# A fourth store buffer in the first pair sweep, and scores made symmetric by transposes in the second

## The chip, the cores and the metric

The kernel runs on one core of a Trainium2 chip. The metric is device time in microseconds (us) from launch to end, the median of several runs. Engines are called PE (TensorE), DVE (VectorE), ACT (ScalarE), POOL (GpSimd) and SP (SyncE, which here only issues DMAs).

## What is computed

Four graph layers run one after the other over 32 graphs of 256 nodes with 128 features each, in float32. Each layer normalises its input over the features, applies ReLU, and adds its output to the residual x. Layer 0 averages over neighbours, layer 1 is a graph attention with four heads, layer 3 a dot-product attention. Layer 2 is the costly one; it works on all pairs of nodes:

```python
D = jnp.abs(x[:, :, None, :] - x[:, None, :, :])
h = jnp.einsum('bijc,oc->bijo', D, W1) + b1        # 128 -> 64 channels for each pair
m = jnp.mean(h, axis=(0, 1, 2)); v = jnp.mean((h - m) ** 2, axis=(0, 1, 2))
h = _leaky((h - m) / jnp.sqrt(v + EPS) * g1 + be1)
s = jnp.einsum('bijo,uo->biju', h, W2)[..., 0] + b2[0]
s = jnp.where(A_init > 0, s, NEG)
A = jax.nn.softmax(s, axis=-1)
y = jnp.einsum('bij,bjc->bic', A, x)               # then a linear layer, a norm over the batch, leaky, a linear layer
```

The mean and the variance of h run over every pair of every graph. So the pairs are swept twice: once for the statistics, once for the scores.

## The kernel before

D is symmetric in i and j, so only half of the pairs is worked on: node i with the 128 nodes after it, around a ring of 256. One graph is cut into 16 **steps**; a step covers 16 nodes with 128 partners each, a tile of 128 channels by 2048 pairs.

**The first sweep** (`first_pass` on four engines) goes through 32 graphs of 16 steps. For each step POOL (line 586, steps in `POOL_AT`) or DVE (line 1376, steps in `DVE_AT`) makes differences in one of eight ring buffers, ACT takes the magnitude in place (line 735), PE multiplies by W1 (line 1029) into one of three PSUM lanes, and DVE takes the statistics (line 1389), three steps behind. 13 of the 16 steps are kept: their product is copied out of PSUM to one of three store buffers `OUTGOING` and written to the DRAM tensor `kept` by SP (line 444). ACT makes 11 of these copies (line 746), three steps behind its magnitudes; DVE makes those of steps 1 and 9 (line 1394), right behind their statistics. A copy first waits until the earlier store from its buffer has landed (`wait_stored`); which buffer a kept step uses is the table

```python
STORE_SLOT = (0, 1, 2, 0, 1, 2, 0, 1, 2, 0, 1, 2, 1)
```

whose entries stand for the steps 0, 1, 2, 4, 5, 6, 7, 9, 10, 11, 12, 14 and 15. The last entry is buffer 1 and so is the second: step 15 of one graph and step 1 of the next follow each other in the same buffer. DVE works its list in order, so what stands behind a waiting copy waits too: after the copy of step 1 that is the difference tile of step 5, which ACT's magnitude of step 5 needs.

**The second sweep** (`second_pass`) makes the scores. The 13 kept steps come back from DRAM into ten buffers (line 469); the steps 3, 8 and 13 (`MADE_AT`) are made anew (DVE line 1478, ACT line 758, PE line 1013, ACT line 767, DVE line 1489). The leaky step is split in two for twelve of the kept steps: PE adds a product of the stored values with WLIN and one of their rectified part with WREL (line 1069, two terms of four matmuls each). Six of these are rectified by DVE (line 1485) and six by ACT (line 776). The made steps and the kept step 14 (`LEAKY_KEPT`) take the full form instead: scale and shift on ACT (lines 767 and 773), leaky on DVE (line 1489), and one term on PE.

The finished half of the scores of a graph is then spread to a full symmetric matrix while the next graph's steps run; these are the `tail` functions, whose places are steps of the next sweep. At step 1 ACT moves the scores out of PSUM (line 802); POOL writes them skewed to the DRAM tensor `skew` in two DMAs (lines 607 and 608) and reads them back as `U` (line 612). At step 10 PE adds U and its transpose into a PSUM bank: four blocks, each a product of the identity with one block of U and a product of another block of U with the identity (lines 1108 and 1109). At step 12 DVE adds the mask (line 1531) and takes the row maximum (line 1533); ACT's exponentials follow at step 14 (line 806), and in the sweep after, normalisation (line 1516), four transposes (line 1088) and the product with x.

All orders are written out by hand, and each engine runs its list in order. `U`, the bank `PS[0]` and the mask buffer exist once. A rectified part goes to one of four buffers, and `wait_rect_free` waits until the step that used the buffer before has been scored. `fold`, a 128 by 128 constant that PE uses once between the sweeps (line 1036), is made at the start by POOL (lines 492 and 498) and lies in columns 7168 to 7295 of YG.

Of the kernel before, what the change touches and what calls it, by code (L numbers as in the profile page):

```python
# [12 lines left out]
P = 128  # L13
B = 32
# [25 lines left out]
MADE = len(MADE_AT)  # L40
STORE_SLOT = (0, 1, 2, 0, 1, 2, 0, 1, 2, 0, 1, 2, 1)
STORE_SLOTS = 3
COPY_ON_DVE = (1, 9)
# [95 lines left out]
def build(nc, x, adj, w_msg, w_upd, bias0, w_l1, b_l1, a_l1, w1, b1, g1, be1, w2, b2, wg, bg, gg, beg, wt, bt, out):  # L139
# [4 lines left out]
    with ExitStack() as ctx:  # L144
# [136 lines left out]
        pstep = sem("pstep")  # L281
        ln_ready = sem("ln_ready")
# [28 lines left out]
        s_out = sem("s_out"); skewed = sem("skewed"); zeroed = sem("zeroed"); u_in = sem("u_in")  # L311
        full_b = sem("full_b"); mask_b = sem("mask_b"); max_b = sem("max_b"); exp_b = sem("exp_b"); rec_b = sem("rec_b")
        norm_b = sem("norm_b"); tr_b = sem("tr_b"); trc_b = sem("trc_b"); 
# [53 lines left out]
        def wait_rect_free(eng, b, k):  # L367

            r = RECT_AT.index(k) - RECT_SLOTS
            if r >= 0:  # L370
                eng.wait_ge(score_b, b * STEPS + RECT_AT[r] + 1)
            elif has(b - 1):
                eng.wait_ge(score_b, (b - 1) * STEPS + RECT_AT[r] + 1)

# [115 lines left out]
        def _(pool):  # L490
            pool.memset(ident[:, :], 0.0).then_inc(const_made, 1)
            pool.memset(fold[:, :], 0.0).then_inc(const_made, 1)
            pool.wait_ge(const_made, 2)
# [3 lines left out]
            for n, off in enumerate((0, MID, -MID)):  # L497
                pool.affine_select(out=fold[:, :], in_=fold[:, :], compare_op=ALU.not_equal, fill=1.0,
                                   base=off, pattern=[[-1, P]], channel_multiplier=1).then_inc(const_made, 1)
                pool.wait_ge(const_made, 4 + n)  # L500
# [4 lines left out]
            pool.wait_ge(const_made, 9)  # L505
            links = [0]
# [20 lines left out]
            def input_norm(i):  # L527

                g = slice(i * (B // X_LOADS) * T, (i + 1) * (B // X_LOADS) * T)
                wide = B // X_LOADS * T  # L530
                root, half = X0[:, 3, g], CONST[:, 1, 0:1].broadcast_to([P, wide])
                pool.wait_ge(x_var, i + 1)
                link(pool.tensor_tensor(root, X0[:, 2, g], half, ALU.pow))
                link(pool.tensor_tensor(X0[:, 4, g], root, root, ALU.mult))
                link(pool.tensor_tensor(X0[:, 4, g], X0[:, 4, g], X0[:, 2, g], ALU.mult))
                link(pool.tensor_scalar(X0[:, 4, g], X0[:, 4, g], -0.5, 1.5, ALU.mult, ALU.add))
                link(pool.tensor_tensor(RSTD[:, g], root, X0[:, 4, g], ALU.mult))
                link(pool.tensor_tensor(X0[:, 4, g], X0[:, 0, g], RSTD[:, g], ALU.mult))
                pool.tensor_scalar(NBIAS[:, g], X0[:, 4, g], -0.5, 0.0, ALU.mult, ALU.add).then_inc(x_norm, 1)

# [41 lines left out]
            for b in range(B):  # L582
                for k in POOL_AT:
# [18 lines left out]
            for b in range(B):  # L602
# [16 lines left out]
        def _(act):  # L619
# [32 lines left out]
            def front(n, u):  # L652
# [9 lines left out]
                if has(n):  # L662

                    if isinstance(n, int) and n in (0, B // X_LOADS):
                        act.wait_ge(x_norm, X_LOADS if n else 1)
                    wait(act, t0, n - 1)
                    normalised(H[:, u, :, :], n, h0)
# [101 lines left out]
            def from_kept(pair, u, k):  # L769

                wait_loaded(act, pair, u, k)
                if k == LEAKY_KEPT:
                    act.activation(K[slot_of(u, k)], K[slot_of(u, k)], ACT.Identity, bias=SHIFT1, scale=SCALE1).then_inc(affine_kept, 1)
# [4 lines left out]
            def second_pass(pair, u):  # L778
                for k in range(STEPS):
# [6 lines left out]
                    p, v, at = after(pair, u, RECT_LEAD, k)  # L786
                    if has(p * 2 + v) and (at in RECT_ON_ACT or at == LEAKY_KEPT):
                        from_kept(p, v, at)
# [43 lines left out]
            root(3)  # L832
            act.wait_ge(ln_ready, 1)

# [28 lines left out]
        def _(pe):  # L863
            pe.wait_ge(const_made, 7)
            pe.wait_ge(par_loaded, 16 * len(params))
# [169 lines left out]
            pe.wait_ge(vstep, 1)  # L1035
            pe.matmul(PS[0][:, 0:2], fold[:, :], small[:, 0:2], start=True, stop=True).then_inc(pstep, 1)
            pe.wait_ge(vstep, 2)
# [9 lines left out]
            def score_matmuls(b, u, k):  # L1047
# [4 lines left out]
                if k in MADE_AT:  # L1052
                    q = MADE_AT.index(k)
                    pe.wait_ge(leaky_made, b * MADE + q + 1)
                    terms = [(W2P, MADE_OUT[(u + q) % 2])]
                elif k == LEAKY_KEPT:
                    pe.wait_ge(leaky_kept, b + 1)
                    terms = [(W2P, K[slot_of(u, k)])]
# [23 lines left out]
            def pe_tail(b, k):  # L1082
# [84 lines left out]
        def _(dve):  # L1167
# [16 lines left out]
            def ln_finish(n_root, n_ln):  # L1184
# [9 lines left out]
                chain(dve.reciprocal(RSTD[:, :], VA))  # L1194
                dve.scalar_tensor_tensor(NBIAS[:, :], MS[:, :], -0.5, RSTD[:, :], ALU.mult, ALU.mult).then_inc(ln_ready, 1)

# [71 lines left out]
            def front(n, u):  # L1268
# [66 lines left out]
                if has(n - 1):  # L1335

                    dve.wait_ge(deg0, n)
                    dve.reciprocal(DEG[:, w, 1, :], DEG[:, w, 0, :]).then_inc(rdeg0, 1)
                if has(n - 5):
                    row_maximum(n - 5, w, 1)  # L1340
                if has(n - 1):

                    dve.wait_ge(rdeg0, n)
                    dve.wait_ge(zub0, n)
# [118 lines left out]
            by_step = ident[:, :].rearrange("p (a k) -> p a k", k=SPAN)  # L1463
            for i, k in enumerate(MADE_AT + (LEAKY_KEPT,)):
                chain(dve.tensor_reduce(sm[:, 32 + i:33 + i], by_step[:, :, k], AX_X, ALU.add))
            chain(dve.tensor_reduce(sm[:, 28:29], sm[:, 32:32 + MADE + 1], AX_X, ALU.add))
            chain(dve.tensor_scalar(sm[:, 28:29], sm[:, 28:29], -1.0, 1.0, ALU.mult, ALU.add))
# [40 lines left out]
            def dve_tail(b, k):  # L1508
# [18 lines left out]
                if k == MASK_AT:  # L1527
# [104 lines left out]
```

## Time and profile before

| | us |
|---|---|
| median of 3 runs (2824.78 to 2826.58) | 2824.9 |
| the profiled execution | 2825.4 |
| its span, first to last instruction | 2823.6 |
| first sweep, about 502 to 1827 of the span | 1325 |
| second sweep, about 1837 to 2655 | 818 |

Over the whole span DVE is busy 83%, ACT 80%, PE 78% and POOL 55%. These shares mix stages with different limits; what bounds each sweep is read from the busy times of its own stretch, and then from which wait ends last inside one graph. In the timeline a row's first number is its start, the second its duration, and the bracket at the end how long the engine had been idle before and what released it. Rows of one engine can overlap by about a tenth of a microsecond, so the time that an instruction costs in a chain is read from start to start.

### The profile page before, as it was taken

Reading aid. Unit: us, or ns where it says so; the run is one execution under the profiler, and the core shown is the slowest. Engines: PE = TensorE matmul, PEld = TensorE weight load, DVE = VectorE, ACT = ScalarE, POOL = GpSimd, SP = SyncE. Lnnn points to the kernel's source line nnn. Section 1 sums busy time; section 2 is a strip of 40 time slices with the busy share of each in tenths; the row PEclk is TensorE's granted clock in tenths of the full one; section 3 lists DMA queues with packets and bytes.
Section 4 is the critical chain, followed back from the end, with each engine's and each line's share of the span. In section 5 each row is a group of like instructions: output and inputs, shape, how many; then the busy total and the mean of one; then the engine's idle time right before and its main releaser. Section 6 shows DMA issues by size and latency. Waiting matters only on the chain.

```text
span 2823.6 us, 52799 instructions
## 1 busy us (share of the span) xinstructions
PE 2200.1 (78%) x16456; PEld 1020.5 (36%) x16456; DVE 2350.1 (83%) x3695; ACT 2269.3 (80%) x2600; POOL 1565.5 (55%) x1226
## 2 busy tenths in 40 slices
PE   3777776677777777777777777689989999998677
PEld 3666665212222111111212222134444444444466
DVE  5999997798898889889888988877777777777566
ACT  2777775789999999999999999877777777777366
POOL 4466665978988888898889888511111111111000
PEclk8999998889999999999999999999999999999689
DMA  3001000434444344444444444488887878788201
GB/s 96 25 28 34 28 21 14 177 148 165 171 163 171 162 170 165 166 168 165 170 163 171 163 171 163 185 319 290 306 308 286 326 286 320 280 295 319 97 21 39
DMA packets 157712, 488.29 MB, mean 173 GB/s; under 512 B 19024, under 2 KB 44688, under 8 KB 157392
## 3 DMA queue, kind: packets, MB, share of 16 engines
q1 hardware_dynamic: 148832, 469.82, 44.0%
q0 software_dynamic: 6224, 17.03, 1.7%
q10 hardware_dynamic: 2592, 0.66, 0.1%
q8 instruction: 31, 0.51, 0.1%
q14 instruction: 33, 0.27, 0.0%
HBM read 252.32 MB, written 235.13 MB: 173 GB/s over the span
## 4 chain that ended last, share of the span: by engine, by line
issue 25%; ACT 23%; PE 21%; DVE 21%; DMA 7%; POOL 2%; ACTq 1%; DVEq 1%; SPq 0%; POOLq 0%
ACT ARENA L735 12%; PE PSUM L1069 7%; ACT YG L746 6%; DVE SM L1389 5%; PE PSUM L1013 4%; DMA STATS<-skew 4%; DVE ARENA L1238 3%; ACT YG L735 3%; DMA ARENA<-kept 2%; DVE YG L1376 2%; DVE YG L1297 2%; PE PSUM L1029 2%; DVE ARENA L1376 1%; PE PSUM L1138 1%; DVE mx L1252 1%
## 5 line engine op out<-in xcount | busy, mean ns | idle before, releaser
L586 POOL TENSOR_TENSOR ARENA<-HT 128x2048 f32<-128x2048 f32 x256 | 921.6, 3627 | 85.0 <-PE PSUM L1029 84.7
L1029 PE MATMUL PSUM<-ARENA,W1T 128*64 128x512 f32 x3072 | 750.3, 620 | 274.6 <-ACT YG L746 266.6
L735 ACT ACTIVATE ARENA<-ARENA 128x2048 f32<-128x2048 f32 x384 | 729.4, 1933 | 76.0 <-DVE ARENA L1376 69.7
L1389 DVE BATCH_NORM_STATS2 SM<-PSUM 128x6 f32<-128x512 f32 x1024 | 649.4, 686 | 53.3 <-PE PSUM L1029 47.6
L1029 PEld LDWEIGHTS PSUM<-ARENA,W1T 128*64 128x64 f32 x3072 | 194.3, 138 | 812.0 <-issue 681.8
L746 ACT ACTIVATE YG<-PSUM 128x1024 f32<-128x1024 f32 x352 | 365.0, 1037 | 1.9 <-DVE SM L1389 1.7
L1029 PE MATMUL PSUM<-YG,W1T 128*64 128x512 f32 x1024 | 250.5, 616 | 62.4 <-ACT YG L746 62.4
L607 POOL DMA_DIRECT2D skew<-HT x32 | 17.7, 552 | 505.9 <-ACT HT L802 489.2
L1376 DVE TENSOR_TENSOR ARENA<-HT,PSUM 128x2048 f32<-128x2048 f32 x128 | 291.2, 2275 | 0.0
L586 POOL TENSOR_TENSOR YG<-HT 128x2048 f32<-128x2048 f32 x64 | 231.7, 3620 | 69.8 <-PE PSUM L1029 68.0
L776 ACT ACTIVATE MN<-ARENA,PC 128x1024 f32<-128x1024 f32 x144 | 164.5, 1144 | 122.5 <-DMA ARENA<-kept 67.6
L735 ACT ACTIVATE YG<-YG 128x2048 f32<-128x2048 f32 x128 | 244.8, 1922 | 0.0
L1069 PE MATMUL PSUM<-MN,WREL 128*32 128x256 f32 x3072 | 237.4, 381 | 0.0
L1478 DVE TENSOR_TENSOR ARENA<-HT 128x2048 f32 (+1 forms) x96 | 220.8, 2301 | 0.0
L1489 DVE SCALAR_TENSOR_TENSOR ARENA<-ARENA 128x1024 f32<-128x1024 f32 x128 | 156.1, 1220 | 60.0 <-ACT ARENA L767 59.6
L1013 PE MATMUL PSUM<-ARENA,W1T 128*64 128x512 f32 x768 | 187.7, 610 | 9.1 <-ACT ARENA L758 9.1
L758 ACT ACTIVATE ARENA<-ARENA 128x2048 f32<-128x2048 f32 x96 | 182.5, 1901 | 9.8 <-DVE ARENA L1478 9.8
L767 ACT ACTIVATE ARENA<-PSUM,PC 128x1024 f32<-128x1024 f32 x96 | 115.3, 1201 | 78.2 <-PE PSUM L1013 77.7
L1069 PE MATMUL PSUM<-ARENA,WLIN 128*32 128x256 f32 x2048 | 160.9, 386 | 0.0
L1029 PEld LDWEIGHTS PSUM<-YG,W1T 128*64 128x64 f32 x1024 | 70.9, 143 | 248.5 <-issue 226.2
L1394 DVE COPY YG<-PSUM 128x1024 f32<-128x1024 f32 x64 | 77.8, 1216 | 83.6 <-DMA kept<-YG 83.6
L1376 DVE TENSOR_TENSOR YG<-HT,PSUM 128x2048 f32<-128x2048 f32 x64 | 145.3, 2271 | 0.0
(242 smaller groups left out, 3726.5 us busy)
## 6 DMA issues: line engine op xcount, KB each, us to landing
kept<-YG SPq DMA_DIRECT2D x416, 512.0 KB, 2.6
ARENA<-kept SPq DMA_DIRECT2D x288, 512.0 KB, 5.4
MN<-kept SPq DMA_DIRECT2D x128, 512.0 KB, 7.7
ARENA<-in_adj_dram SPq DMA_DIRECT2D x32, 256.0 KB, 2.7
STATS<-skew POOLq DMA_DIRECT2D x32, 256.0 KB, 3.3
resid<-YG SPq DMA_DIRECT2D x32, 128.0 KB, 1.7
masks<-MN SPq DMA_DIRECT2D x1, 4096.0 KB, 11.2
H<-masks SPq DMA_DIRECT2D x32, 128.0 KB, 6.1
```

The costliest lines, as they stand in the source:

```text
L586: pool.tensor_tensor(pairs(PD[k % RING]), ahead(b, k), here(b, k), ALU.subtract).then_inc(diff_pool, 1)
L735: act.activation(PD[k % RING], PD[k % RING], ACT.Abs).then_inc(abs_a, 1)
L746: act.activation(OUTGOING[STORE_SLOT[m]], lane(phase, k), ACT.Copy).then_inc(copied_act, 1)
L758: act.activation(MD[(u + q) % 2], MD[(u + q) % 2], ACT.Abs).then_inc(abs_b, 1)
L776: act.activation(rect_of(k), K[slot_of(u, k)], ACT.Relu, bias=SHIFTA).then_inc(rect_act, 1)
L1013: ins = pe.matmul(channels[half * MID:(half + 1) * MID, c * 512:(c + 1) * 512], W1T[:, :], split[:, 2 * c:2 * c + 2, half, :], start=True, ...
L1029: ins = pe.matmul(lane(phase, k)[half * MID:(half + 1) * MID, c * 512:(c + 1) * 512], W1T[:, :], split[:, 2 * c:2 * c + 2, half, :], start ...
L1069: ins = pe.matmul(SCORE[u][g * ROWS:(g + 1) * ROWS, :], weights[:, at:at + ROWS], moving[:, g * N:(g + 1) * N], start=k == 0 and i == 0, s ...
L1376: dve.tensor_tensor(pairs(PD[k % RING]), ahead(b, k), here_in_psum(k), ALU.subtract).then_inc(diff_dve, 1)
L1389: ins = dve.bn_stats(BNS[:, k * 12 + i * 6:k * 12 + i * 6 + 6], lane(phase, k)[:, i * 512:(i + 1) * 512])
L1478: dve.tensor_tensor(pairs(MD[(u + q) % 2]), ahead(b, MADE_AT[q]), here(b, MADE_AT[q]), ALU.subtract).then_inc(diff_b, 1)
L1489: dve.scalar_tensor_tensor(out, out, LEAK, out, ALU.mult, ALU.max).then_inc(ready, 1)
```

## The change

Four things are edited. (1) There is a fourth store buffer, in columns 7168 to 8191 of YG, and the table of buffers changes, so that no two neighbours in the order share one, also from one graph to the next: step 15 now uses buffer 2 and step 1 of the next graph buffer 1, which step 11 used last. (2) `fold`, whose place that was, moves to `H[:, 0, 0, :]` and is made by POOL after its last difference of the first sweep. (3) At step 10 of the second sweep PE makes only the four transposes, and DVE adds U itself behind the mask with three more additions (256, 128 and 128 columns); the next read of `skew` into U waits for these. (4) Step 9 joins step 14 in the full leaky form: ACT scales and shifts it in its place, DVE makes it leaky in its list at step 8, and PE has one term for it. Eleven steps are left to be rectified, so that the four buffers no longer fall on the same steps in each graph. Besides, three semaphores are merged into others.

```diff
-STORE_SLOT = (0, 1, 2, 0, 1, 2, 0, 1, 2, 0, 1, 2, 1)
-STORE_SLOTS = 3
+STORE_SLOT = (0, 1, 2, 3, 0, 1, 2, 3, 0, 1, 2, 3, 2)
+STORE_SLOTS = 4
...
-RECT_ON_ACT = (1, 4, 6, 9, 12, 15)
-LEAKY_KEPT = 14
+RECT_ON_ACT = (1, 4, 6, 12, 15)
+LEAKY_KEPT = (9, 14)
...
-        fold = YG[:, 7168:7168 + P]
+        fold = H[:, 0, 0, :]
...
             elif has(b - 1):
-                eng.wait_ge(score_b, (b - 1) * STEPS + RECT_AT[r] + 1)
+                before = max(i for i in range(len(RECT_AT)) if i % RECT_SLOTS == r)
+                eng.wait_ge(score_b, (b - 1) * STEPS + RECT_AT[before] + 1)
...
-                wait(pool, full_b, b)
+                wait(pool, own_b, b)
                 pool.dma_start(U[:, :, :], skew[:, :, :].rearrange("t p j -> p t j")).then_inc(u_in, 16)
...
-                    for i, (own, other) in enumerate(blocks):
-                        dst = PS[0][:, i * P:(i + 1) * P]
-                        pe.matmul(dst, ident[:, :], own, start=True, stop=False)
-                        ins = pe.matmul(dst, other, ident[:, :], start=False, stop=True)
+                    for i, other in enumerate((U[:, 0, 0:P], U[:, 1, P:N], U[:, 0, P:N], U[:, 1, 0:P])):
+                        ins = pe.transpose(PS[0][:, i * P:(i + 1) * P], other, ident[:, :])
                     ins.then_inc(full_b, 1)
...
-                    if k == LEAKY_KEPT - 1:
-                        dve.wait_ge(affine_kept, pair * 2 + (u + 1))
-                        leaky(K[slot_of(u, LEAKY_KEPT)], leaky_kept)
+                    if k + 1 in LEAKY_KEPT:
+                        dve.wait_ge(affine_kept, (pair * 2 + u) * len(LEAKY_KEPT) + LEAKY_KEPT.index(k + 1) + 1)
+                        leaky(K[slot_of(u, k + 1)], leaky_kept)
...
                     dve.tensor_tensor(SM[:, 0, :], PS[0][:, :], MNB, ALU.add).then_inc(mask_b, 1)
                     dve.wait_ge(mask_b, b + 1)
+                    dve.tensor_tensor(SM[:, 0, 0:N], SM[:, 0, 0:N], U[:, 0, :], ALU.add)
+                    dve.tensor_tensor(SM[:, 0, N + P:2 * N], SM[:, 0, N + P:2 * N], U[:, 1, 0:P], ALU.add)
+                    dve.tensor_tensor(SM[:, 0, N:N + P], SM[:, 0, N:N + P], U[:, 1, P:N], ALU.add).then_inc(own_b, 1)
+                    dve.wait_ge(own_b, b + 1)
```

Two places show what stands where. The first is PE's list in the second sweep, from the pair product of step 13 to the symmetric scores at step 10 (MN and ARENA hold the kept steps, STATS holds U); before:

```order
L1013 MATMUL PSUM<-ARENA,W1T 64x512 x4
L1069 MATMUL PSUM<-ARENA,WLIN 32x256 x4
L1069 MATMUL PSUM<-MN,WREL 32x256 x4
L1069 MATMUL PSUM<-ARENA,WLIN 32x256 x4
L1069 MATMUL PSUM<-MN,WREL 32x256 x4
L1108 MATMUL PSUM<-STATS,ident 128x128
L1109 MATMUL PSUM<-ident,STATS 128x128
```

and now:

```order
L1015 MATMUL PSUM<-ARENA,W1T 64x512 x4
L1072 MATMUL PSUM<-ARENA,W2P 32x256 x4
L1072 MATMUL PSUM<-ARENA,WLIN 32x256 x4
L1072 MATMUL PSUM<-MN,WREL 32x256 x4
L1108 MATMUL PSUM<-ident,STATS 128x128 x4
```

Step 9 has lost one of its two terms, and the pair of products of lines 1108 and 1109, which stands there four times before, has become four transposes.

The second is DVE's list over the same stretch, from the rectified steps 10 and 11 (line 1485) over the difference tile of step 3 and the leaky of step 13 to mask, maximum and the leaky of step 14 (SM are the scores of a graph); before:

```order
L1485 TENSOR_SCALAR MN<-ARENA,PC 128x1024 x2
L1478 TENSOR_TENSOR ARENA<-HT 128x2x8x128
L1489 SCALAR_TENSOR_TENSOR ARENA<-ARENA 128x1024
L1531 TENSOR_TENSOR SM<-PSUM,H 128x512
L1533 TENSOR_REDUCE mx<-SM 128x2
L1489 SCALAR_TENSOR_TENSOR ARENA<-ARENA 128x1024
```

and now:

```order
L1484 TENSOR_SCALAR MN<-ARENA,PC 128x1024
L1488 SCALAR_TENSOR_TENSOR ARENA<-ARENA 128x1024
L1484 TENSOR_SCALAR MN<-ARENA,PC 128x1024
L1477 TENSOR_TENSOR ARENA<-HT 128x2x8x128
L1488 SCALAR_TENSOR_TENSOR ARENA<-ARENA 128x1024
L1530 TENSOR_TENSOR SM<-PSUM,H 128x512
L1532 TENSOR_TENSOR SM<-SM,STATS 128x256
L1533 TENSOR_TENSOR SM<-SM,STATS 128x128
L1534 TENSOR_TENSOR SM<-SM,STATS 128x128
L1536 TENSOR_REDUCE mx<-SM 128x2
L1488 SCALAR_TENSOR_TENSOR ARENA<-ARENA 128x1024
```

The leaky of step 9 stands between the two rectified steps, and the three additions of U stand between mask and maximum, ahead of the leaky of step 14.

## Rows read from the trace of the kernel before

**Rows 1.** Busy time by stretch: the two sweeps (us, engines, clock, DMA share, GB/s)
```profile
core 0: us, PE busy (x) PEld busy (x) DVE busy (x) ACT busy (x) POOL busy (x), PEclk, DMA share, GB/s
...
560.00:1860.00 1300.00, 967.08 (x4144) 262.79 (x4147) 1163.28 (x1420) 1217.79 (x846) 1094.18 (x305) 0.96 0.42 169
1860.00:2680.00 820.00, 735.04 (x8569) 373.43 (x8562) 597.36 (x700) 583.93 (x619) 125.72 (x160) 0.95 0.79 286
```
**Rows 2.** Waits of DVE and ACT, 496 to 1830: total us, times, longest
```profile
DVE YG L1394 <- DMA kept<-YG: 83.6, 31, 2.8
...
ACT ARENA L735 <- DVE ARENA L1376: 69.7, 32, 15.2
```
**Rows 3.** Timeline of one graph change in the first sweep, DVE and ACT
```profile
726.50 1.07 ACT L746 ACTIVATE YG<-PSUM 128x1024 f32<-128x1024 f32 x1
...
730.11 1.98 ACT L735 ACTIVATE ARENA<-ARENA 128x2048 f32<-128x2048 f32 x1
730.36 1.23 DVE L1394 COPY YG<-PSUM 128x1024 f32<-128x1024 f32 x1 [2.69 <-DMA kept<-YG]
...
731.57 2.28 DVE L1376 TENSOR_TENSOR ARENA<-HT,PSUM 128x2048 f32<-128x2048 f32 x1
...
733.89 1.91 ACT L735 ACTIVATE ARENA<-ARENA 128x2048 f32<-128x2048 f32 x1 [1.80 <-DVE ARENA L1376]
735.70 1.01 ACT L746 ACTIVATE YG<-PSUM 128x1024 f32<-128x1024 f32 x1
...
736.61 3.78 ACT L735 ACTIVATE YG<-YG 128x2048 f32<-128x2048 f32 x2
```
**Rows 4.** Waits of PE, 1840 to 2690
```profile
PE PSUM L1108 <- DMA STATS<-skew: 61.4, 17, 12.0
```
**Rows 5.** Timeline of a second-sweep graph whose U is in time
```profile
2020.27 1.41 DVE L1485 TENSOR_SCALAR MN<-ARENA,PC 128x1024 f32<-128x1024 f32 x2
...
2020.80 1.14 ACT L776 ACTIVATE MN<-ARENA,PC 128x1024 f32<-128x1024 f32 x1
...
2026.22 1.22 DVE L1489 SCALAR_TENSOR_TENSOR ARENA<-ARENA 128x1024 f32<-128x1024 f32 x1 [2.00 <-ACT ARENA L767]
2026.65 0.30 PEld L1108 LDWEIGHTS PSUM<-STATS,ident 128*128 128x128 f32 x2 [0.41 <-issue]
...
2028.63 0.64 PE L1069 MATMUL PSUM<-ARENA,WLIN 128*32 128x256 f32 x8
2028.74 0.69 DVE L1531 TENSOR_TENSOR SM<-PSUM,H 128x512 f32<-128x512 f32 x1 [1.29 <-PE PSUM L1109]
...
2030.07 1.21 DVE L1489 SCALAR_TENSOR_TENSOR ARENA<-ARENA 128x1024 f32<-128x1024 f32 x1
...
2031.33 0.64 PE L1069 MATMUL PSUM<-ARENA,W2P 128*32 128x256 f32 x8 [0.34 <-DVE ARENA L1489]
```
**Rows 6.** Timeline of two second-sweep graphs whose U is late
```profile
2002.89 0.49 PE L1108 MATMUL PSUM<-STATS,ident 128*128 128x128 f32 x2 [2.76 <-DMA STATS<-skew]
...
2008.24 1.04 PE L1069 MATMUL PSUM<-ARENA,W2P 128*32 128x256 f32 x16
...
2299.36 0.49 PE L1108 MATMUL PSUM<-STATS,ident 128*128 128x128 f32 x2 [3.00 <-DMA STATS<-skew]
...
2304.05 0.64 PE L1069 MATMUL PSUM<-ARENA,W2P 128*32 128x256 f32 x8 [0.34 <-DVE ARENA L1489]
```
**Rows 7.** Four transposes and two score terms on PE; an addition of 256 columns on DVE
```profile
2013.81 0.66 PE L1088 MATMUL PSUM<-ident,SM 128*128 128x128 f32 x4
2014.39 0.64 PE L1069 MATMUL PSUM<-ARENA,WLIN 128*32 128x256 f32 x8
2014.85 0.62 PE L1069 MATMUL PSUM<-MN,WREL 128*32 128x256 f32 x8
...
L1323 DVE TENSOR_TENSOR YG<-XR,PSUM 128x256 f32<-128x256 f32 x32 | 13.2, 411 | 11.0 <-PE PSUM L983 11.0
```
**Rows 8.** Busy time by stretch: around a late U, columns as in rows 1
```profile
2000.00:2004.00 4.00, 1.24 (x13) 1.11 (x10) 1.54 (x2) 4.00 (x4) 0.23 (x1) 0.99 1.03 393
2004.00:2008.00 4.00, 4.00 (x37) 2.62 (x39) 2.17 (x3) 0.87 (x2) 0.00 (x0) 0.58 0.97 386
```

More of the change, by code:

```diff
@@ L367, in wait_rect_free @@
         def wait_rect_free(eng, b, k):
-            r = RECT_AT.index(k) - RECT_SLOTS
-            if r >= 0:
-                eng.wait_ge(score_b, b * STEPS + RECT_AT[r] + 1)
+            r = RECT_AT.index(k)
+            if r >= RECT_SLOTS:
+                eng.wait_ge(score_b, b * STEPS + RECT_AT[r - RECT_SLOTS] + 1)
             elif has(b - 1):
-                eng.wait_ge(score_b, (b - 1) * STEPS + RECT_AT[r] + 1)
+                before = max(i for i in range(len(RECT_AT)) if i % RECT_SLOTS == r)
+                eng.wait_ge(score_b, (b - 1) * STEPS + RECT_AT[before] + 1)
         def rect_of(k):
@@ L491, in _ @@
             pool.memset(ident[:, :], 0.0).then_inc(const_made, 1)
-            pool.memset(fold[:, :], 0.0).then_inc(const_made, 1)
-            pool.wait_ge(const_made, 2)
+            pool.wait_ge(const_made, 1)
             pool.affine_select(out=ident[:, :], in_=ident[:, :], compare_op=ALU.not_equal, fill=1.0,
                                base=0, pattern=[[-1, P]], channel_multiplier=1).then_inc(const_made, 1)
[L497 to L500, printed above, removed]
             pool.memset(ones[:, :], 1.0).then_inc(const_made, 1)
@@ L504, in _ @@
             pool.memset(CONST[:, 1, :], -0.5).then_inc(const_made, 1)
-            pool.wait_ge(const_made, 9)
+            pool.wait_ge(const_made, 5)
             links = [0]
@@ L538, in input_norm @@
                 link(pool.tensor_tensor(X0[:, 4, g], X0[:, 0, g], RSTD[:, g], ALU.mult))
-                pool.tensor_scalar(NBIAS[:, g], X0[:, 4, g], -0.5, 0.0, ALU.mult, ALU.add).then_inc(x_norm, 1)
+                pool.tensor_scalar(NBIAS[:, g], X0[:, 4, g], -0.5, 0.0, ALU.mult, ALU.add).then_inc(norm_ready, 1)
             def row_bias(out, bias):
@@ L587, in _ @@
                                        ALU.subtract).then_inc(diff_pool, 1)
+            pool.wait_ge(t0, B)
+            pool.memset(fold, 0.0).then_inc(const_made, 1)
+            for n, off in enumerate((0, MID, -MID)):
+                pool.wait_ge(const_made, n + 6)
+                pool.affine_select(out=fold, in_=fold, compare_op=ALU.not_equal, fill=1.0,
+                                   base=off, pattern=[[-1, P]], channel_multiplier=1).then_inc(const_made, 1)
             def gathered(b):
@@ L664, in front @@
                     if isinstance(n, int) and n in (0, B // X_LOADS):
-                        act.wait_ge(x_norm, X_LOADS if n else 1)
+                        act.wait_ge(norm_ready, X_LOADS if n else 1)
                     wait(act, t0, n - 1)
@@ L771, in from_kept @@
                 wait_loaded(act, pair, u, k)
-                if k == LEAKY_KEPT:
+                if k in LEAKY_KEPT:
                     act.activation(K[slot_of(u, k)], K[slot_of(u, k)], ACT.Identity, bias=SHIFT1, scale=SCALE1).then_inc(affine_kept, 1)
@@ L786, in second_pass @@
                     p, v, at = after(pair, u, RECT_LEAD, k)
-                    if has(p * 2 + v) and (at in RECT_ON_ACT or at == LEAKY_KEPT):
+                    if has(p * 2 + v) and (at in RECT_ON_ACT or at in LEAKY_KEPT):
                         from_kept(p, v, at)
@@ L832, in _ @@
             root(3)
-            act.wait_ge(ln_ready, 1)
+            act.wait_ge(norm_ready, X_LOADS + 1)
             def layer3(n, u):
@@ L863, in _ @@
         def _(pe):
-            pe.wait_ge(const_made, 7)
+            pe.wait_ge(const_made, 3)
             pe.wait_ge(par_loaded, 16 * len(params))
@@ L1035, in _ @@
             pe.wait_ge(vstep, 1)
-            pe.matmul(PS[0][:, 0:2], fold[:, :], small[:, 0:2], start=True, stop=True).then_inc(pstep, 1)
+            pe.wait_ge(const_made, 9)
+            pe.matmul(PS[0][:, 0:2], fold, small[:, 0:2], start=True, stop=True).then_inc(pstep, 1)
             pe.wait_ge(vstep, 2)
@@ L1055, in score_matmuls @@
                     terms = [(W2P, MADE_OUT[(u + q) % 2])]
-                elif k == LEAKY_KEPT:
-                    pe.wait_ge(leaky_kept, b + 1)
+                elif k in LEAKY_KEPT:
+                    pe.wait_ge(leaky_kept, b * len(LEAKY_KEPT) + LEAKY_KEPT.index(k) + 1)
                     terms = [(W2P, K[slot_of(u, k)])]
@@ L1194, in ln_finish @@
                 chain(dve.reciprocal(RSTD[:, :], VA))
-                dve.scalar_tensor_tensor(NBIAS[:, :], MS[:, :], -0.5, RSTD[:, :], ALU.mult, ALU.mult).then_inc(ln_ready, 1)
+                dve.scalar_tensor_tensor(NBIAS[:, :], MS[:, :], -0.5, RSTD[:, :], ALU.mult, ALU.mult).then_inc(norm_ready, 1)
             def input_stats(i):
@@ L1335, in front @@
                 if has(n - 1):
-                    dve.wait_ge(deg0, n)
-                    dve.reciprocal(DEG[:, w, 1, :], DEG[:, w, 0, :]).then_inc(rdeg0, 1)
+                    dve.wait_ge(deg0, 2 * n - 1)
+                    dve.reciprocal(DEG[:, w, 1, :], DEG[:, w, 0, :]).then_inc(deg0, 1)
                 if has(n - 5):
@@ L1341, in front @@
                 if has(n - 1):
-                    dve.wait_ge(rdeg0, n)
+                    dve.wait_ge(deg0, 2 * n)
                     dve.wait_ge(zub0, n)
@@ L1463, in _ @@
             by_step = ident[:, :].rearrange("p (a k) -> p a k", k=SPAN)
-            for i, k in enumerate(MADE_AT + (LEAKY_KEPT,)):
+            for i, k in enumerate(MADE_AT + LEAKY_KEPT):
                 chain(dve.tensor_reduce(sm[:, 32 + i:33 + i], by_step[:, :, k], AX_X, ALU.add))
-            chain(dve.tensor_reduce(sm[:, 28:29], sm[:, 32:32 + MADE + 1], AX_X, ALU.add))
+            chain(dve.tensor_reduce(sm[:, 28:29], sm[:, 32:32 + MADE + len(LEAKY_KEPT)], AX_X, ALU.add))
             chain(dve.tensor_scalar(sm[:, 28:29], sm[:, 28:29], -1.0, 1.0, ALU.mult, ALU.add))
```

9 lines of the change are left out of this document (3 added, 6 removed).

## The prediction, made before the changed kernel ran

> **What bounds the kernel now.** I read the busy times by stretch first. In the first sweep ACT is busy 1218 of 1300 us and DVE 1163; in the second PE is busy 735 of 820, DVE 597 and ACT 584, with the DMA engines at 0.79 [rows 1]. So a wait of ACT costs time in the first sweep, and work of PE costs time in the second, unless something waits ahead of it.
>
> Then the waits. In the first sweep DVE's copy waits 31 times, 83.6 us in all, for a store to land, and ACT's magnitudes wait 32 times, 69.7 us, for a difference tile of DVE [rows 2]. One of these is 15.2 us long and stands once, near the start; the other 31 share 54.5, or 1.76 each. The timeline of one graph joins the two [rows 3]: ACT copies step 15 from 726.50 to 727.57; DVE's copy of step 1, in the same buffer, can only start at 730.36, after 2.69 us of idling; the difference behind it ends at 733.85, and ACT starts on it at 733.89. ACT's own pace is a magnitude per 1.81 us (733.89 to 735.70) and a copy per 0.91 (735.70 to 736.61). From 730.11 the next start was due at 731.92 and came at 733.89: 1.97 us lost per graph.
>
> In the second sweep PE waits 17 times, 61.4 us in all, for U to come back from DRAM [rows 4]: in every other graph. So there are two kinds of graphs, sixteen each, which I cost apart: U in time [rows 5] and U late [rows 6].
>
> **The fourth buffer.** Step 1's copy goes to a buffer whose last store is four kept steps older, so DVE's 2.69 us go. What is late next? The difference would end at 733.85 - 2.69 = 731.16, and ACT is free at 731.92: it is early by 0.76, and ACT runs on. Step 15's copy now follows step 12's in a buffer, three ACT steps later (at least 3 x 1.81 = 5.4 us), while a store takes about 2.8 (727.57 to 730.36) [rows 3]: no new wait. DVE has 1300 - 1163 = 137 us of idle time in the sweep, 84 of them the wait that goes [rows 1, 2], so it can follow ACT closely but not far. Gain: 31 x 1.97 = **61 us**; bounds 54.5 (the recorded idle) and 64 (if ACT also loses its last crumbs).
>
> `fold` moves behind POOL's last difference; POOL runs ahead of ACT there, and PE needs it only after the last statistics. At the start POOL waits for the first load in any case. Both cost nothing. One more small reduction between the sweeps costs some 0.2 us.
>
> **Step 10, PE.** The eight products take 2026.65 to 2028.63, 1.98 us [rows 5]; four transposes take 2013.81 to 2014.39, 0.58 [rows 7]. Saved: 1.40. **Step 9, PE.** A term lasts 2014.39 to 2014.85, some 0.45 [rows 7]. Saved: 0.45. Together 1.85 us a graph, 59 us if PE alone set the time.
>
> **The same two edits on DVE.** The leaky of step 9 is one more instruction of 1.22 us [rows 5]. The additions: one of 256 columns lasts 0.41 where it reads PSUM [rows 7]; the two of 128 lie between half of that and all of it, so 0.82 to 1.23 for the three. I take 0.9, near the lower end, since durations overlap back to back. PE waits for DVE right behind them: the leaky of step 14 already ends 0.34 us too late for PE [rows 5].
>
> *U in time.* DVE first: after the rectified steps 10 and 11 there come a difference and a short statistic, and DVE is done 2.00 us ahead of the leaky of step 13 at 2026.22, that is at 2024.22. The leaky of step 9 now stands between the two rectified steps. Step 10's ends near 2021.0 (two in 1.41 from 2020.27), but ACT's pass over step 9 ends at 2020.80 + 1.23 = 2022.03 (the scale and shift takes a little longer than the 1.14 shown), so DVE waits 1.0 and works 1.22: done at 2026.44, and the leaky of step 13 starts 0.2 later, ending at 2027.65. Mask to leaky of step 14 took 1.33 (2028.74 to 2030.07) and takes 0.9 more, so that leaky starts at 2027.65 + 2.23 = 2029.88 and ends at 2031.1, against 2031.28 before. PE's step 14 starts at 2031.15 instead of 2031.33. PE itself would have been ready 1.85 + 0.34 = 2.2 us earlier: here DVE takes the saving back. Gain 0.2 of 2.2: **16 x 0.2 = 3 us**.
>
> *U late.* PE waits at step 10 whatever it saved before it, so step 9's 0.45 is lost; the DMA engines are full there (share 1.03 and 0.97) [rows 8]. From the start of step 10 to step 14 the trace has two cases [rows 6]: 2299.36 to 2304.05, 4.69 us, and 2002.89 to 2008.24 + 0.43 = 2008.67, 5.78, where the granted clock was 0.58 over four us behind the wait [rows 8], part of it at 1.2 GHz. Now it takes 0.58 for the transposes, 2.23 from the mask to the leaky and 1.22 for that, with handovers 4.1; at the low clock the transposes take 0.6 more and the rest is DVE's. Gain 0.6 or 1.1 to 1.6; with half of each kind about 1.0: **16 x 1.0 = 16 us**. The last graph's tail, which runs alone, gives another 1.
>
> *What else is moved.* The read into U waits for DVE's additions of the graph before, done half a sweep earlier; POOL holds only the reading of the residual behind it. With eleven rectified steps the wrap of the four buffers makes DVE's part of step 2 wait until step 15 of the graph before is scored. DVE comes there behind the leaky of step 14, a rectified step and a difference, PE behind step 14, a made pair and step 15: within a microsecond of each other. DVE may lose up to that; the normalisation is queued behind it, for which PE waits at step 1. I take 0, with up to 0.3 a graph (10 us) in the range.
>
> **Sum.** Against the profiled execution, 2825.4 (span 2823.6 and 1.8 around it; the median, 2824.9, is 0.5 below): 61 + 3 + 16 + 1 = 81 gained, **2744**.
>
> **The rivals.**
> - *PE keeps all its saving.* DVE has room after all, or U comes earlier, and the 59 count in full: 2825 - 61 - 59 = 2705. For it: PE is the busiest engine there [rows 1]. Against: the walk through rows 5, where the leaky of step 14 ends last. 0.10.
> - *The first sweep gives half.* DVE, with 53 us of idle time left, is late for some other tile: -30 instead of -61: 2775. 0.10.
> - *The buffer changes nothing.* Something else (SP's order, another store) holds the same copy: 2825 - 20 = 2805. For it: nothing in rows 3. 0.07.
> - *The clock falls behind the transposes.* At a late U the clock fell after PE had idled for 2.76 us [rows 6, 8]. Now PE also idles some 2 us ahead of step 14 in the other graphs. If this brought the clock down in all 32 graphs for as long as in rows 8, PE would lose 4 x 0.42 = 1.7 us in each, 54 in all: 2798. The Trainium skill ("TensorE: Matmul & The Clock Gate", Part 4, PE-mode transpose) says that a transpose does not count as activity for the clock, which speaks against putting transposes in place of products; in this trace the four transposes at 2013.81 ran as fast as in the rest of the sweep. 0.06.
> - *DVE becomes the bound of the second sweep; slower.* It gets 1.22 + 0.9 = 2.1 us more in each graph, 68 in all. If its waits (for ACT, for loads) cannot shrink, all of that is on the path and PE's saving is worth nothing; from a fall of the first gain below 68 the kernel gets slower: 2825 - 61 + 68 = 2832. Against: DVE is busy 597 of 820 us [rows 1], and its waits of 2.00 and 1.29 [rows 5] are room. 0.05.
>
> **How the numbers follow.** The forecast as summed, 2725 to 2765, has 0.62; it is the likeliest, so 2744 is the time. The range takes in the first two rivals and part of the fourth: 2704 to 2785. Faster by over 0.2% (about what a measurement of this kernel can tell from no change): 0.94, all cases but the last and a sliver; within it 0.01; slower 0.05.
>
> **What would show it.** In the first sweep DVE's wait for `kept` and ACT's for DVE are gone, and a graph takes 38.8 to 39.0 us. In the second, PE has a new wait of 1.5 to 2.2 us ahead of step 14's term, released by DVE's leaky, in graphs whose U is in time; DVE's wait ahead of the mask shrinks to nothing there; PE's wait for U stays near 60 us. I am wrong if ACT still waits for DVE at step 5, if PE shows no wait at step 14, or if PE's wait for U moves by over 20 us.

## The result

The changed kernel takes 2804.8 us (median of 4 runs, 2797.2 to 2806.7) against 2824.8: a ratio of 0.9924, 95% interval 0.9905 to 0.9943. It is faster, by 20 us where 81 were forecast, and the time lies outside the range of 2704 to 2785. The spans split at two points that each trace shows: POOL's first difference of the first sweep, and DVE's last copy of statistics at its end.

| us | before | after | gained | forecast |
|---|---|---|---|---|
| up to the first sweep | 500.2 | 497.3 | 2.9 | 0 |
| first sweep | 1327.0 | 1320.1 | 6.9 | 61 |
| the rest (second sweep and tail) | 996.4 | 985.6 | 10.8 | 20 |
| span | 2823.6 | 2803.0 | 20.6 | 81 |

The first line is chance: over the other ten profiles that stand below, this point lies between 495.6 and 500.6. So 17.7 of the span's 20.6 us are the change's.

**First sweep.** The waits answer to [rows 2] (columns as there). DVE's copy of step 1 (now line 1393) waits for no store any more, and still ACT waits for DVE as before.

```profile
engine line waited for: us in total, times, longest us
DVE SM L1388 <- PE PSUM L1031: 47.0, 109, 3.1
...
ACT ARENA L737 <- DVE ARENA L1375: 63.2, 31, 15.2
```

Of DVE's groups of instructions in this sweep (busy time, mean ns of one, idle time ahead) one has changed. It is the copy in `save_batch_stats`, which puts the mean and variance of the graph before, two columns, into their place in SBUF (line 1405, before 1406). It lasted 0.16 us in the loop and now lasts 2.75. Before:

```profile
L1406 DVE COPY PT<-PT 128x2 f32 x30 | 4.8, 159 | 0.0
```

Now, with the copies of the first and the last graph in a line of their own (16.41 us and 0.17):

```profile
L1405 DVE COPY PT<-PT 128x2 f32 x30 | 82.3, 2745 | 0.0
...
L1405 DVE COPY PT<-PT 128x2 f32<-128x2 f32 x2 | 16.6, 8292 | 0.0
```

The timeline of a graph change, for POOL, DVE and ACT, answers to [rows 3]:

```profile
598.74 7.21 POOL L581 TENSOR_TENSOR ARENA<-HT 128x2048 f32<-128x2048 f32 x2 [0.86 <-PE PSUM L1031]
...
602.10 1.21 DVE L1393 COPY YG<-PSUM 128x1024 f32<-128x1024 f32 x1
...
603.22 2.75 DVE L1405 COPY PT<-PT 128x2 f32 x1
...
605.89 2.27 DVE L1375 TENSOR_TENSOR ARENA<-HT,PSUM 128x2048 f32<-128x2048 f32 x1
...
606.95 7.21 POOL L581 TENSOR_TENSOR ARENA<-HT 128x2048 f32<-128x2048 f32 x2 [0.99 <-PE PSUM L1031]
...
608.20 1.91 ACT L737 ACTIVATE ARENA<-ARENA 128x2048 f32<-128x2048 f32 x1 [1.60 <-DVE ARENA L1375]
```

The copy ends at 605.97, and POOL's run of differences at 598.74 + 7.21 = 605.95. So it is in all 30 graphs of the loop: the copy starts inside a difference of POOL and ends 0.02 to 0.03 us after it. A graph takes 40.62 us, where it took 40.83. The same two engines in the trace of the kernel before, in the first graph and in one of the loop; the prediction had not put them side by side:

```profile
553.98 14.36 POOL L586 TENSOR_TENSOR ARENA<-HT 128x2048 f32<-128x2048 f32 x4
...
554.81 13.55 DVE L1406 COPY PT<-PT 128x2 f32<-128x2 f32 x1
...
601.75 7.21 POOL L586 TENSOR_TENSOR ARENA<-HT 128x2048 f32<-128x2048 f32 x2 [0.86 <-PE PSUM L1029]
...
607.89 1.23 DVE L1394 COPY YG<-PSUM 128x1024 f32<-128x1024 f32 x1 [2.69 <-DMA kept<-YG]
...
609.03 0.16 DVE L1406 COPY PT<-PT 128x2 f32 x1
...
609.96 3.63 POOL L586 TENSOR_TENSOR ARENA<-HT 128x2048 f32<-128x2048 f32 x1 [1.00 <-PE PSUM L1029]
```

In the loop the wait for the store put the copy at 609.03, 0.07 us into the microsecond in which POOL stood still (608.96 to 609.96). Only in the first graph POOL was running, and the copy took 13.55 us, until POOL was done at 568.34.

**Second sweep.** PE's waits answer to [rows 4] and to the last line of [rows 5]:

```profile
engine line waited for: us in total, times, longest us
PE PSUM L1108 <- DMA STATS<-skew: 62.1, 17, 11.6
PE PSUM L1072 <- DVE ARENA L1488: 38.4, 25, 2.2
```

The wait for U is as long as before, and there is the new one ahead of step 14. One graph whose U is in time, DVE and PE, and then the busy time in stretches of 2 us (PE first, the granted clock third from the end):

```profile
2164.05 0.68 DVE L1530 TENSOR_TENSOR SM<-PSUM,H 128x512 f32<-128x512 f32 x1
...
2164.72 0.61 PE L1072 MATMUL PSUM<-ARENA,W2P 128*32 128x256 f32 x8
2164.76 0.43 DVE L1532 TENSOR_TENSOR SM<-SM,STATS 128x256 f32<-128x256 f32 x1
...
2166.22 1.21 DVE L1488 SCALAR_TENSOR_TENSOR ARENA<-ARENA 128x1024 f32<-128x1024 f32 x1
...
2167.49 0.64 PE L1072 MATMUL PSUM<-ARENA,W2P 128*32 128x256 f32 x8 [2.15 <-DVE ARENA L1488]
```

```profile
2164.00:2166.00 2.00, 1.34 (x28) 0.52 (x16) 1.93 (x6) 2.00 (x2) 0.00 (x0) 1.00 0.87 315
2166.00:2168.00 2.00, 0.51 (x8) 0.16 (x8) 2.00 (x3) 0.55 (x2) 0.00 (x0) 1.00 0.98 348
2168.00:2170.00 2.00, 2.00 (x10) 0.69 (x8) 2.00 (x2) 1.90 (x5) 0.00 (x0) 0.59 0.89 272
2170.00:2172.00 2.00, 2.00 (x12) 0.32 (x12) 0.30 (x1) 0.38 (x1) 0.00 (x0) 0.55 0.69 240
```

PE stands still for 2.15 us, and in the next four us its granted clock is 0.59 and 0.55, mostly the level of 1.2 GHz. I counted as a fall a granted clock under 0.9 in the 9 us from the start of the symmetric scores. Of the 15 graphs whose U is in time (PE waits for it in the other 17) none had one before, and 6 have one now. Behind a late U there were falls before too.

### The profile page after: what moved, and what is told of

It reads as the page before. It is cut to its first block, busy times and chain, and to the rows that moved or that the text cites. A ratio compares the mean times of both kernels' runs of the same rounds, so it can differ in the third digit from the quotient of the medians.

```text
span 2803.0 us, 51861 instructions
## 1 busy us (share of the span) xinstructions
PE 2155.7 (77%) x15816; PEld 960.8 (34%) x15816; DVE 2493.0 (89%) x3824; ACT 2271.1 (81%) x2600; POOL 1552.3 (55%) x1226
## 4 chain that ended last, share of the span: by engine, by line
ACT 27%; issue 26%; DVE 22%; PE 16%; DMA 4%; POOL 2%; DVEq 1%; ACTq 1%; POOLq 0%
ACT ARENA L737 13%; ACT YG L748 6%; PE PSUM L1072 5%; DVE SM L1388 5%; PE PSUM L1015 4%; DMA STATS<-skew 4%; ACT YG L737 4%; DVE ARENA L1237 3%; PE PSUM L1031 2%; ACT ARENA L760 2%; DVE YG L1296 2%; DVE ARENA L1488 2%; PE PSUM L1137 1%; DVE ARENA L1477 1%; DVE mx L1251 1%
## 5 line engine op out<-in xcount | busy, mean ns | idle before, releaser
L1072 PE MATMUL PSUM<-MN,WREL 128*32 128x256 f32 x2816 | 225.4, 393 | 0.0
L778 ACT ACTIVATE MN<-ARENA,PC 128x1024 f32<-128x1024 f32 x128 | 146.2, 1143 | 92.6 <-PE PSUM L1072 48.0
L1488 DVE SCALAR_TENSOR_TENSOR ARENA<-ARENA 128x1024 f32<-128x1024 f32 x144 | 175.2, 1217 | 28.5 <-ACT ARENA L775 16.7
L650 ACT ACTIVATE ARENA<-ARENA,mx 128x256 f32<-128x256 f32 x256 | 109.2, 497 | 43.1 <-DVE mx L1251 42.6
```

The source lines that it names most:

```text
L778: act.activation(rect_of(k), K[slot_of(u, k)], ACT.Relu, bias=SHIFTA).then_inc(rect_act, 1)
L1072: ins = pe.matmul(SCORE[u][g * ROWS:(g + 1) * ROWS, :], weights[:, at:at + ROWS], moving[:, g * N:(g + 1) * N], start=k == 0 and i == 0, s ...
L1488: dve.scalar_tensor_tensor(out, out, LEAK, out, ALU.mult, ALU.max).then_inc(ready, 1)
```

## The experiments

There are two questions: what keeps DVE's copy, and what the second sweep's edits are worth singly. The expectations name theories by letters. For the copy, P says that it waits for POOL, and F that its time belongs to the instruction or its place, whatever POOL does. For the clock, C says that PE's gap ahead of step 14 brings it down, T that the transposes do, gap or none, and N that something else holds the step behind. Stretches are as in the table above; "falls" are graphs of 15 as just counted.

| kernel | median us | first sweep | the rest | falls |
|---|---|---|---|---|
| before | 2824.8 | 1327.0 | 996.4 | 0 |
| after | 2804.8 | 1320.1 | 985.6 | 6 |
| before_two_cols | 2810.6 | 1314.8 | 997.4 | 0 |
| two_cols | 2729.8 | 1251.5 | 979.9 | 4 |
| first_only | 2750.3 | 1251.5 | 997.4 | 0 |
| copy_early | 2761.8 | 1281.4 | 988.0 | 6 |
| leaky_first | 2775.8 | 1320.4 | 955.1 | 0 |
| both | 2708.4 | 1251.1 | 962.0 | 0 |
| nine_only | 2745.8 | 1251.5 | 993.8 | 0 |
| sym_only | 2722.5 | 1251.7 | 970.4 | 0 |
| both_again | 2711.0 | 1251.7 | 958.5 | 1, the sweep's last |
| sym_leaky_first | 2722.5 | 1251.5 | 962.4 | 0 of 16 |

**two_cols** and **before_two_cols**: the copy of two columns as two of one column, in the changed kernel and in the one before.

```diff
-                dve.tensor_copy(BAG[:, bass.ds(b * 2, 2)], AGG[:, 0:2]).then_inc(agg_saved, 1)
+                dve.tensor_copy(BAG[:, bass.ds(b * 2, 1)], AGG[:, 0:1])
+                dve.tensor_copy(BAG[:, bass.ds(b * 2 + 1, 1)], AGG[:, 1:2]).then_inc(agg_saved, 1)
```

> The changed kernel, with one edit in the first sweep: DVE's copy of a graph's two statistics (2 columns, SBUF to SBUF) is written as two copies of one column each. Theory P (the copy of two columns cannot start while POOL works through its differences, as the one-column copy in front of the statistics can): the 2.75 us of this copy fall to about 0.3, the 16.4 us once near the start too, ACT's wait at step 5 (63 us in all) goes to under 15, a graph takes 38.7 to 39.0 us instead of 40.62, total 2735 (2728 to 2748). Theory F (the time is that of fetching or address arithmetic at this place, whatever the copy is): two such copies take as long or twice as long, 2805 to 2890.

Measured: 2729.8 us (2725.4 to 2736.5), ratio 0.9668 (0.9638 to 0.9699). POOL and DVE at a graph change of two_cols:

```profile
698.39 7.21 POOL L581 TENSOR_TENSOR ARENA<-HT 128x2048 f32<-128x2048 f32 x2 [0.83 <-PE PSUM L1031]
...
701.75 1.20 DVE L1393 COPY YG<-PSUM 128x1024 f32<-128x1024 f32 x1
702.88 0.14 DVE L1405 COPY PT<-PT 128x1 f32 x1
702.94 0.14 DVE L1406 COPY PT<-PT 128x1 f32 x1
703.00 2.28 DVE L1375 TENSOR_TENSOR ARENA<-HT,PSUM 128x2048 f32<-128x2048 f32 x1
```

POOL is as busy as before (until 705.60), and both copies pass: from the start of the first to that of the difference behind them it takes 0.12 us. Of the 64 copies of this trace 62 start inside a difference of POOL, and these last 0.15 us at most. ACT has no wait for DVE's differences left. A graph takes 38.84 us (the copy at line 1399 starts at 698.12 and at 736.96). Theory F would have kept the 2.75 us or doubled them, so it does not hold.

> The kernel before, with the same edit. Theory P: the wait for the store stays (31 times, 2.7 us each) and still hides everything behind it, so 30 graphs keep 40.83 us; only the one long copy near the start (13.55 us) goes: 2825 - 13 = 2812 (2808 to 2817). Theory F: nothing gained, 2825 or a little more. If the store wait were not the bound in the kernel before, this would gain as much as in the changed kernel, 2755.

Measured: 2810.6 us (2808.0 to 2818.3), ratio 0.9954 (0.9935 to 0.9973). The store wait is as it was, 31 times. ACT still waits 32 times, but its one wait of 15.2 us is gone and the longest is 1.9:

```profile
DVE YG L1394 <- DMA kept<-YG: 83.4, 31, 2.8
...
ACT ARENA L735 <- DVE ARENA L1376: 57.9, 32, 1.9
```

So each edit alone moves the first sweep little, 6.9 us (the buffer) and 12.2 (the copy), and both together 75.5.

**copy_early**: the copy of two columns in the changed kernel, one place earlier in DVE's list.

```diff
-                    if k == STATS_LAG + 2 and has(b - 1):
+                    if k == STATS_LAG + 1 and has(b - 1):
                         save_batch_stats(b - 1)
```

> The changed kernel with the copy of two statistics one place earlier in DVE's list: between the second and the third pair of statistics behind the one that makes them, 2.4 us sooner. Theory P (it waits for POOL to come to the end of what it can do): POOL is then at the start of a stretch of some 5 us, the copy lasts about 5 us in place of 2.75, what follows it comes 2 to 2.5 us later, a graph takes 42.5 to 43.2 us, total 2880 (2850 to 2900). Theory F (a fixed time of this instruction): 2.75 us as now, total 2800 to 2810.

Measured: 2761.8 us (2759.7 to 2769.8), ratio 0.9776 (0.9760 to 0.9792). The numbers of both theories were wrong: it is faster than the changed kernel. POOL and DVE in the timeline:

```profile
716.89 3.63 POOL L581 TENSOR_TENSOR ARENA<-HT 128x2048 f32<-128x2048 f32 x1 [0.83 <-PE PSUM L1031]
...
719.05 1.49 DVE L1405 COPY PT<-PT 128x2 f32 x1
...
720.47 3.63 POOL L581 TENSOR_TENSOR ARENA<-HT 128x2048 f32<-128x2048 f32 x1
```

The copy ends at 720.54, and POOL's next difference starts at 720.47. It waits for the end of the one difference that is running, not of the run of two; all 30 graphs of the loop show the same, 1.48 to 1.55 us each. So the wait belongs to POOL's instruction and is not a fixed time, which speaks for P against F, but what I had priced, a wait to the end of POOL's stretch, shows only in the first graph (15.26 us).

**first_only**: two_cols with the second sweep of the kernel before.

> The four store buffers and the one-column copies in the first sweep, and the second sweep of the kernel before (products instead of transposes, no additions of U, step 9 in two terms). Against the kernel before with one-column copies alone (2810.6) this is the buffer by itself: if the store's wait was worth the 61 us that were predicted, 2750 (2742 to 2757); against the changed kernel with one-column copies (2729.8) it gives the worth of the second sweep's edits: some 11 us by the two profiles, so 2741. If DVE's 53 us of idle time don't do and a new wait comes up, 2765 to 2780.

Measured: 2750.3 us (2747.7 to 2756.0), ratio 0.9743 (0.9724 to 0.9763). Against before_two_cols the fourth buffer by itself is worth 2810.6 - 2750.3 = 60.3 us (63.3 by the first sweeps of the two profiles). The second sweep's edits are worth 2750.3 - 2729.8 = 20.5 by the medians and 17.5 by these two profiles (10.8 in the first pair); with the falls as they vary from run to run it cannot be told closer than 10 to 20.

**leaky_first** and **both**: the leaky of step 14 moves ahead of the mask in DVE's list of the changed kernel; the kernel called both has the one-column copies as well.

```diff
-                    if k + 1 in LEAKY_KEPT:
-                        dve.wait_ge(affine_kept, (pair * 2 + u) * len(LEAKY_KEPT) + LEAKY_KEPT.index(k + 1) + 1)
-                        leaky(K[slot_of(u, k + 1)], leaky_kept)
+                    at = {8: 9, 12: 14}.get(k)
+                    if at is not None:
+                        dve.wait_ge(affine_kept, (pair * 2 + u) * len(LEAKY_KEPT) + LEAKY_KEPT.index(at) + 1)
+                        leaky(K[slot_of(u, at)], leaky_kept)
```

> The changed kernel, with one edit in the second sweep: DVE makes step 14 leaky ahead of the mask and the three additions instead of behind them. Theory C (PE's new gap of 2 us ahead of step 14 costs itself and lets the clock fall behind it): the gap goes, the clock stays at its upper level behind step 14 in graphs whose U is in time (7 of 15 fell in the changed kernel), their stretch from symmetric scores to the next symmetric scores falls from 26.4 to 24.3 to 25.3 us; total 2775 (2765 to 2786). Theory T (the transposes bring the clock down, gap or none): it still falls in 6 or more of 15, total 2785 to 2797. Theory N (something else, a load or ACT, holds the step behind 14): 2800 to 2808.

Measured: 2775.8 us (2775.2 to 2777.2), ratio 0.9829 (0.9803 to 0.9855). A graph whose U is in time, and its 9 us (columns as above):

```profile
2200.35 2.33 DVE L1488 SCALAR_TENSOR_TENSOR ARENA<-ARENA 128x1024 f32<-128x1024 f32 x2
...
2202.31 1.07 PE L1072 MATMUL PSUM<-ARENA,W2P 128*32 128x256 f32 x16
2202.61 0.68 DVE L1531 TENSOR_TENSOR SM<-PSUM,H 128x512 f32<-128x512 f32 x1
```

```profile
2199.97:2208.97 9.00, 8.01 (x112) 3.71 (x108) 8.90 (x15) 8.37 (x10) 0.00 (x0) 1.00 0.93 309
```

Step 14 follows step 13 without a gap, the clock is 1.00 in all 15 such graphs (6 of 15 had fallen in the changed kernel, where the expectation says 7), and the transposes are still there. So theory T does not hold. From the symmetric scores of a graph whose U is in time to the next ones it takes 25.46 us in the mean, where it took 26.71: 24.3 to 25.3 had been expected. Graphs with U late gained too (22.24 to 21.58). A new wait of PE for the normalised scores, 25.5 us in 17, takes a part back.

> Both edits in the changed kernel. The sweeps follow one another, so the gains add: 2805 - 70 - 30 = 2705 by P and C (2695 to 2725). By F and C 2775, by P and N 2735, by F and N 2805.

Measured: 2708.4 us (2706.0 to 2715.5), ratio 0.9586 (0.9560 to 0.9612). The gains nearly add: singly they are 75.0 and 29.0 us, together 96.4. With the one-column copies in place the move of the leaky is worth 21.4.

**sym_only** and **nine_only**: two_cols with one of the second sweep's two edits left out. The cut below is sym_only's, without the second full step; nine_only has the products of the kernel before in place of the transposes and additions.

```diff
-RECT_ON_ACT = (1, 4, 6, 12, 15)
-LEAKY_KEPT = (9, 14)
+RECT_ON_ACT = (1, 4, 6, 9, 12, 15)
+LEAKY_KEPT = (14,)
```

> As the changed kernel with one-column copies (2729.8), but step 9 is rectified again: the transposes and the additions alone. If the leaky of step 9 on DVE makes most of PE's gap ahead of step 14 (1.98 us), the gap falls to about 1.3 us, fewer graphs with U in time show a fallen clock (0 to 3 of 15 where 4 and 6 were seen), and this is as fast or faster, though PE has one term more: 2715 to 2732. If the additions make the gap, it stays at 1.8 or more, the falls too, and it is slower by the term: 2735 to 2742.

Measured: 2722.5 us (2719.5 to 2727.4), ratio 0.9640 (0.9621 to 0.9660). PE's wait for DVE at the score terms:

```profile
PE PSUM L1072 <- DVE ARENA L1489: 23.7, 22, 1.2
```

The gap ahead of step 14 is 1.21 us in graphs with U in time, and none of them shows a fall. From the symmetric scores to step 14 PE takes 4.17 us here, 4.69 before and 4.9 to 5.2 in the changed kernel. So the leaky of step 9 on DVE adds 0.7 to 1.0 us there, more than the 0.45 that it saves PE; the other 1.2 us of the gap are there without it. That this kernel beats two_cols by 7 us is likely but not certain, for the ranges overlap (two_cols had 2725.4 to 2736.5).

> As the changed kernel with one-column copies (2729.8), but with the eight products and without the additions of U: step 9 in the full form alone. PE loses 0.45 us of work ahead of step 10 and gets no gap ahead of step 14 worth naming (under 0.7), the clock behind it doesn't fall in graphs whose U is in time; these gain 0.45 each, the others nothing, for they wait for U: 7 us less than the first sweep's edits alone, 2732 to 2746.

Measured: 2745.8 us (2742.0 to 2752.0), ratio 0.9725 (0.9703 to 0.9746). So, from the 2750.3 of first_only on, the second full step alone gains 4.5 us (7 were expected, and the ranges overlap), the transposes alone gain 27.8, and the two together 20.5.

**sym_leaky_first** and **both_again**: is the second full step worth its place once the leaky of step 14 stands ahead of the mask? The first is sym_only with that move; the second is the kernel of both once more.

> The changed kernel with one-column copies, the leaky of step 14 ahead of the mask, and step 9 rectified again (no second full step). Against both edits with the second full step (2708): PE has one term of 0.45 us more in each graph, which costs 7 us in the sixteen whose U is in time; DVE has 1.22 us less in each, which can take up to that from PE's new wait for the normalised scores (25.5 us in 17 waits). If DVE is what PE waits for, 2692 to 2705; if PE's own work is, 2708 to 2718.

Measured: 2722.5 us (2711.5 to 2726.5), ratio 0.9640 (0.9620 to 0.9661), outside both ranges.

> The kernel with both edits (2708.4 in the first set) once more on the same chip, for the comparison: 2704 to 2712.

Measured: 2711.0 us (2702.5 to 2711.7), ratio 0.9584 (0.9561 to 0.9606). By the medians the full step at 9 is then worth 11 us; the two profiles, 962.4 and 958.5 in the rest, show 4, and the ranges touch. Its sign is likely, its size open. Without the full step the move of the leaky itself shows no gain by the medians (2722.5 in sym_only and here) and 8 us by the profiles (970.4 and 962.4).

## Why the prediction was wrong

- **The fourth buffer, 61 us.** That DVE's wait goes was right, and so was its size: with the copy out of the way the buffer is worth 60.3 us, and a graph takes 38.84 us where 38.8 to 39.0 was forecast. What failed is the step "the difference would end at 733.85 - 2.69". It moved all that stands behind the wait by the length of the wait, at the durations that it had there. The 0.16 us copy between wait and difference was that short only because the wait had carried it into a pause of POOL. Moved forward, it runs into POOL's difference and waits until that ends: 2.75 us came in place of 2.69. ACT still waits for DVE at step 5, which the prediction had named as a sign of being wrong. So 6.9 us were left of 61, and these 54 us are most of the miss. That the two waits are so nearly equal is chance.
- The Trainium skill ("SBUF — State Buffer", Who interferes with whom) states that VectorE and GpSimd share a pair of SBUF ports, which a copy between SBUF tensors in its two-port form needs, and that whoever issues first holds it for the whole instruction. The trace agrees: in 30 of 30 graphs of the loop the copy of two columns lasts until the POOL difference in which it starts is done. The runs here show the wait and what ends it, and that one column passes; that the ports are the reason is the page's.
- **The sign in the trace of before.** Among the 32 waits of ACT the prediction saw one of 15.2 us near the start and left it unexplained. Its cause was this copy, 13.55 us long behind a busy POOL, and before_two_cols takes it away. An outlier on the very line that an edit moves was the row to read.
- **The rivals.** "The buffer changes nothing" had the time, 2805, with 0.07, but as a wait of the same copy; it was the next instruction in DVE's list. That the time agrees is luck, for this rival counted the second sweep's 20 us in full and nothing for the first. It should have been asked of each instruction between the wait and its consumer what else it needs.
- **U late, 16 us.** From the start of a late graph's symmetric scores to that of the next (in time) it took 23.55 us in the mean of 15 (the first from 1904.62 to 1928.76, starts of line 1108) and takes 22.24 (the first from 1896.40 to 1918.13). The forecast, 1.0 and the 0.45 of step 9 that lies in this stretch, was 1.45; 1.31 was measured. So the mechanism and the size were right. By kind it is 22.69 to 21.73 without a fall of the clock and 24.12 to 22.37 with one. Falls are 12 of 15 now; with the old second sweep they were 9, 12 and 10 (before, before_two_cols, first_only).
- **U in time, 3 us.** Here the mechanism was right and the result wrong. DVE took the saving back, the new wait ahead of step 14 is 2.0 to 2.2 us as forecast, and DVE no longer waits ahead of the mask. From the symmetric scores to ACT's move of the finished scores (line 802, now 804) it was 11.28 us. By the forecast it would be 11.28 + 0.45 - 0.2 = 11.5, and in the eight graphs without a fall it is 11.50 to 11.70 (the last graph, whose end differs, is left aside). But in the six with a fallen clock it is 12.39 to 13.39. The mis-sized term is the clock, which the sum had at nothing and a rival had at 0.06, for all 32 graphs. It came true in 6 of 15, at 1.4 us each by this move and at 1.0 by the start of the next symmetric scores (26.28 without a fall, 27.29 with one): 6 to 9 us in all. The second sweep missed its forecast by 9.2, of which the graphs with U late make 2.
- The Trainium skill's statement that a transpose does not count as busy time for the clock in the way that a product does ("TensorE: Matmul & The Clock Gate", Part 4: PE-mode transpose) stood with that rival. In leaky_first, both and sym_only the transposes are there and the falls in graphs with U in time are gone, so here the gap decided and the transposes alone did nothing. No run has the gap without the transposes, so whether they help the fall along is not shown.
- **What was priced at nothing.** PE's wait for U stayed (61.4 and 62.1). DVE's wait at a rectified step for the scored step 15 did come, 40.4 us in 32, where it had been one wait of 1.3. DVE's waits for loads at these steps fell meanwhile from 46.7 us to 6.5, so little of it may be new loss. No run takes it away alone, so its price is not shown.

## What to carry to other kernels

When a wait goes, re-time every instruction behind it at its new place, and ask of each what else was true at the old one: which engine stood still then, and which port or buffer it left free. An instruction whose duration is 0.16 us in 31 cases and 13.55 in one is a wait in disguise. And where an edit puts work on the engine that feeds the bound one, look first whether its list can be put in an order that feeds before it tidies up: moving one leaky ahead of the mask was worth 29 us in the changed kernel (2804.8 to 2775.8) and 21 with the one-column copies (2729.8 to 2708.4), about as much as the edits it repaired. Where step 9 is not in the full form, the medians show nothing for it.

## What the runs showed of the hardware

- A DVE copy of two float32 columns within SBUF does not get done while one of POOL's differences between SBUF tensors runs: 30 of 30 in the loop of the changed kernel end 0.02 to 0.03 us behind such a difference. A copy of one column does get done: 0.14 us with POOL busy, 62 times in two_cols. The profile books the wait as the copy's own busy time, 98.9 us in its two rows, and no row of the waits names it.
- In the loop the copy got in between two differences of POOL that followed each other without a pause (copy_early, 720.54). In the first graph of the changed kernel it did not: it stood from 548.94 to 565.35 while POOL started four more. What tells the two apart is open; no run was made for it.
- Behind the gap ahead of step 14 the granted clock fell to the level of 1.2 GHz in 6, 4 and 6 of 15 graphs, where PE stood still for about 2 us (after, two_cols, copy_early). Without that gap (leaky_first, both) and where it was 1.2 us at most (sym_only) it stayed at 1.00 in all 15. The length of the gap does not tell the graphs apart: in the changed kernel it was 1.96 to 2.20 us where the clock fell and 1.95 to 2.16 where it did not, but for the last graph (1.57, no fall).
